# Sixteen-head attention: probabilities split in SBUF and turned by DMA transposes instead of on TensorE

**Trace summary.** One profiled execution on the slowest core, in us unless ns is written; L12 is line 12 of the kernel. 1 busy time (PEld: TensorE's weight loads), 2 busy tenths in 40 slices (PEclk: granted clock), 3 DMA queues, 4 the chain that ended last, 5 costly groups with the idle time before them and its releaser, 6 DMA issues.

```text
span 505.2 us, 9010 instructions
## 1 busy us (share of the span) xinstructions
PE 483.6 (96%) x3333; PEld 328.7 (65%) x3333; DVE 345.6 (68%) x846; ACT 271.3 (54%) x601; POOL 127.7 (25%) x107
## 2 busy tenths in 40 slices
PE   9999999999998899899999999999999999999992
PEld 7666665457664555456545687888888788774551
DVE  4572746987356967567377877878899779774335
ACT  3877852837841336981169246999775444312101
POOL 2855131300002000356036840334201021120003
PEclk9999999999998999999999999999999999999998
DMA  8995634000000100367459840143364003792001
GB/s 294 298 300 104 160 65 94 1 0 3 1 0 1 32 0 2 63 113 138 124 168 163 151 167 1 48 121 85 122 248 198 2 1 119 244 356 115 1 2 42
DMA packets 79003, 52.42 MB, mean 104 GB/s; under 512 B 52464, under 2 KB 74992, under 8 KB 78832
## 3 DMA queue, kind: packets, MB, share of 16 engines
q1 hardware_dynamic: 78528, 51.11, 36.8%
q10 hardware_dynamic: 432, 0.73, 0.4%
HBM read 38.73 MB, written 0.52 MB: 78 GB/s over the span
## 4 chain that ended last, share of the span: by engine, by line
PE 60%; DVE 17%; issue 10%; ACT 5%; POOL 3%; DMA 3%; SPq 1%; DVEq 0%; ACTq 0%; POOLq 0%
PE ps L828 8%; PE ps L810 7%; PE ps L662 7%; PE ps L696 5%; PE ps L1040 3%; PE ps L1069 3%; PE ps L730 3%; PE ps L795 3%; PE ps L698 3%; PE ps L782 2%; PE ps L487 2%; DMA ctx_tr<-in_ctx 2%; DVE mx L1737 2%; PE ps L679 2%; POOL arena L1475 2%
## 5 line engine op out<-in xcount | busy, mean ns | idle before, releaser
L662 PE MATMUL ps<-ctx_tr,qtl 128*128 128x512 f16 x384 | 89.6, 379 | 0.3 <-ACT ctx_tr L1198 0.2
L1221 ACT ACTIVATE arena<-ps 128x512 f32<-128x512 f32 x64 | 37.8, 593 | 52.7 <-PE ps L662 51.4
L662 PEld LDWEIGHTS ps<-ctx_tr,qtl 128*128 128x128 f16 x384 | 36.7, 98 | 41.2 <-issue 1.7
L696 PE MATMUL ps<-ctx_nat,pt 128*128 128x512 f16 x152 | 52.1, 379 | 0.2 <-DMA pt<-arena 0.2
L1475 POOL TENSOR_TENSOR arena<-arena 128x512 f16<-128x512 f32 x32 | 37.8, 1186 | 44.4 <-DVE arena L1760 44.4
L1437 POOL TENSOR_TENSOR rstd<-mv,small 128x2 f32<-128x2 f32 x13 | 9.1, 701 | 156.1 <-DVE mv L1582 152.8
L828 PE MATMUL ps<-arena,ctx_tr 128*128 128x256 f16 x384 | 47.8, 273 | 0.5 <-DVE ctx_tr L1924 0.3
L1206 ACT ACTIVATE arena<-arena,small 128x512 f32<-128x512 f32 x64 | 45.5, 712 | 1.3 <-DVE small L1746 1.1
L1737 DVE TENSOR_REDUCE mx<-arena 128x1 f32<-128x512 f32 x64 | 40.5, 678 | 4.5 <-ACT arena L1221 4.1
L698 PE MATMUL ps<-ctx_nat,pt 128*128 128x256 f16 x152 | 41.4, 273 | 0.0
L828 PEld LDWEIGHTS ps<-arena,ctx_tr 128*128 128x128 f16 x384 | 36.4, 98 | 7.6 <-issue 1.7
(11 more groups left out here) (351 smaller groups left out, 1014.0 us busy)
## 6 DMA issues: line engine op xcount, KB each, us to landing
ctx_nat<-in_w_e SPq DMA_DIRECT2D x8, 1024.0 KB, 10.3
ctx_tr<-in_w_e SPq DMA_DIRECT2D x6, 1024.0 KB, 12.0
work<-in_ctx SPq DMA_DIRECT2D x8, 512.0 KB, 6.5
ctx_tr<-in_ctx SPq DMA_DIRECT2D x8, 512.0 KB, 8.6
work<-in_w_vo SPq DMA_DIRECT2D x8, 512.0 KB, 4.0
ctx_nat<-in_w_l SPq DMA_DIRECT2D x4, 512.0 KB, 4.6
arena<-in_w_e SPq DMA_DIRECT2D x2, 1024.0 KB, 7.3
wts<-in_rows SPq DMA_DIRECT2D x1, 1024.0 KB, 4.6
```

The costliest lines, as they stand in the source:

```text
L662: mm = pe.matmul(ps[:, n % 2, :], qtl[:, qh, d, u * P:(u + 1) * P], CT[:, t0:t0 + KT, kh, d, :], start=(i == 0 and d == 0), stop=(i == 2 a ...
L696: pe.matmul(ps[:, acc, :], pt[:, 0, i * P:(i + 1) * P], CN[:, t].rearrange("p h d -> p (h d)"), start=(c == 0 and i == 0), stop=False, ski ...
L1221: act.activation(S[:, n % SRING, :], ps[:, n % 2, :], ACT.Copy).then_inc(s("score_copied"), 1)
```

**Old kernel.**

| what | us |
|---|---|
| time before, median of 3 runs | 508.22 (507.1 to 509.03) |
| the profiled execution's own time | 507.09 |
| its span in the profile | 505.2 |
| TensorE busy / VectorE busy | 483.6 / 345.6 |
| ScalarE busy / GpSimd busy | 271.3 / 127.7 |

**Computes.**

```python
def _L1_attn_ref(x, Q, K, VO):
    xq = jnp.einsum('btd,hrd->bthr', x, Q)
    xk = jnp.einsum('bud,hrd->buhr', x, K)
    scores = jnp.einsum('bthr,buhr->bthu', xq, xk) / sqrt(dim)
    attn = jax.nn.softmax(scores, axis=3)
    return jnp.einsum('bthu,bud,hde->bte', attn, x, VO)
...
    x = x + _L0_xattn_ref(_layernorm(x, axis=-1), ctx_1024, ctx_1024, ...)
    x = x + _L0_attn_ref(_layernorm(x, axis=-1), ...)
    x = x + _L0_ffn_ref(_layernorm(x, axis=-1), ...)
    x = x + _L1_xattn_ref(_layernorm(x, axis=-1), ctx_1024, ...)
    x = x + _L1_attn_ref(_layernorm(x, axis=-1), L1_attn_Q, L1_attn_K, L1_attn_VO)
    x = x + _L1_ffn_ref(_layernorm(x, axis=-1), ...)
    return x
```

**Patch.** The probabilities are split where they are, in SBUF: `hi5` and `lo5` read the divided fp32 values and write two fp16 halves into `N5` (two places). One DMA transpose per step, of both halves together, turns them into one of four places (`halves5`), and `mix5` waits for that transpose. The 128 turns on TensorE and their PSUM banks fall away. The loads of the `VO` matrices and of the last layer's weights are dealt out between the transposes of the same queue at fixed steps, the first expert weights in pieces of 512 KB. The merged orders of all engines are new; of these long strings the middle lines of ScalarE's are shown. `POOL_FROM` is 32, so that all 32 low halves stay on VectorE. The other stages' operations and the amounts loaded are as before, apart from their order.

```diff
+TURN5 = 4
+POOL_FROM = 32
+WEIGHTS6_AT = 16
+NAT5 = 2
+VO_AT = {2: 3, 3: 5, 4: 7, 5: 9, 6: 11, 7: 13}
+ROWS_AT, W1_AT = 18, 19
...
+def lo_of(i):
+    on_pool = [k for k in range(i + 1) if k >= POOL_FROM]
+    return ("l_pt_lo", i + 1) if i < POOL_FROM else ("l_pt_lo_pool", len(on_pool))
+
+
+def turned5(i):
+    k = i % TURN5
+    return "dma_turned%d" % k, 16 * ((k < 2) * (NG - PE_TURNS) // 2 + (2 * NJ - PE_TILES) // 4 + i // TURN5 + 1)
+
...
-    "2E 2a C a C a E C a 2E C E 2a C 2a E C E C a 8E a 9C E C 2E C E 2C E C 3E 2C 3e 8E 6e r e 3r q 2r q 2r 2p 2A 2p "
-    "2v p 2B p 2A p v N v B 2v N B v 2A 2v N B v A v A N B 3v N 2v 2B N 2A N 2v p v B A N A B 2v B v N 2v A B A N 4v "
+    "E C 3E 2a C a C a E 2C a 8E a 9C E C 2E C E C E C E C 2E 2C e 3E 3e 4E 3e E 2e v e 4r v q v q 4r 2v p 2v 2A 3p "
+    "2B 2p 2A B p 2N v B A p A B N 3v B 2A N B 2v N v B A N A B 2v N v B 2A N B 4v B N 2A N B 2v B 2v N 2A v N v B 2v "
...
+        halves5 = [pt2[:, 0], pt2[:, 1]] + [qtl[:, 0], qtl[:, 1]]
+        N5 = tail[:, 1024:2048].bitcast(F16).rearrange("p (r h u t k) -> p r h u t k", r=NAT5, h=2, u=2, t=2)
...
+        def by_keys(a):
+
+            return a.rearrange("p u t k -> p t u k")
...
-                load_w1(e)
-            for q in range(2, H5 // 2):
-                load_vo(q)
-            sp.wait_ge(s("vo_hi"), H5)
-            sp.wait_ge(s("vo_lo"), H5)
-            sp.dma_start(w6i, w_in).then_inc(s("w6i_in"), 16)
-            for dst, src in ((w6o, w_out), (wgt, w_gate), (b1c, b_e1)):
-                sp.dma_start(dst, src).then_inc(s("w6_in"), 16)
-            for e in range(E6):
-                sp.dma_start(b2r[64 * (e % 2):64 * (e % 2) + 64, e // 2, :], b_e2[e].partition_broadcast(64)).then_inc(s("w6_in"), 16)
-            sp.wait_ge(s("l_proj"), H5)
-            sp.dma_start(work[:, 3072:3600], consts6).then_inc(s("w6_in"), 16)
-            sp.wait_ge(s("l_pv"), H5)
-            sp.dma_start(r6, rows6.partition_broadcast(P)).then_inc(s("w6_in"), 16)
-            for e in range(4):
-                load_w1(e)
+                load_w1(e, 0)
+                load_w1(e, 1)
+
+            for i in range(2 * H5):
+                for q in range(2, H5 // 2):
+                    if VO_AT[q] == i:
+                        load_vo(q)
+                if i == WEIGHTS6_AT:
+                    sp.wait_ge(s("vo_hi"), H5)
+                    sp.wait_ge(s("vo_lo"), H5)
+                    sp.dma_start(w6i, w_in).then_inc(s("w6i_in"), 16)
+                if i == WEIGHTS6_AT + 1:
+                    for dst, src in ((w6o, w_out), (wgt, w_gate), (b1c, b_e1)):
+                        sp.dma_start(dst, src).then_inc(s("w6_in"), 16)
+                for e in range(E6):
+                    if i == WEIGHTS6_AT + 2 + e // 3:
+                        sp.dma_start(b2r[64 * (e % 2):64 * (e % 2) + 64, e // 2, :], b_e2[e].partition_broadcast(64)).then_inc(s("w6_in"), 16)
+                if i == ROWS_AT - 1:
+                    sp.wait_ge(s("l_proj"), H5)
+                    sp.dma_start(work[:, 3072:3600], consts6).then_inc(s("w6_in"), 16)
+                if i in (ROWS_AT, ROWS_AT + 1):
+                    sp.wait_ge(s("l_pv"), H5)
+                    cols = slice(1024 * (i - ROWS_AT), 1024 * (i - ROWS_AT) + 1024)
+                    sp.dma_start(r6[:, cols], rows6[cols].partition_broadcast(P)).then_inc(s("w6_in"), 16)
+                if W1_AT <= i < W1_AT + 8:
+                    load_w1((i - W1_AT) // 2, (i - W1_AT) % 2)
+
+                sp.wait_ge(s(lo_of(i)[0]), lo_of(i)[1])
+                if i >= TURN5:
+                    sp.wait_ge(s("l_pv"), i - TURN5 + 1)
+                sp.dma_start_transpose(halves5[i % TURN5].rearrange("p h (t q) -> p (h t) q", q=P),
+                                       N5[:, i % NAT5].rearrange("p h u t k -> p (h u t k)")).then_inc(s(turned5(i)[0]), 16)
...
-            def turn5(i):
-                pe.wait_ge(s("l_norm"), i + 1)
-                if i >= 2:
-                    pe.wait_ge(s("l_pt_lo"), i - 1)
-                for u in range(2):
-                    for t in range(2):
-                        mm = pe.transpose(ps[:, 2 + i % 2, (2 * u + t) * P:(2 * u + t + 1) * P],
-                                          P5[:, i % 2, t, u * P:(u + 1) * P], ident)
-                mm.then_inc(s("l_pt"), 1)
-
             def mix5(i):
                 b = i // H5
-                pe.wait_ge(s("l_pt_lo"), i + 1)
+                pe.wait_ge(s(turned5(i)[0]), turned5(i)[1])
                 pe.wait_ge(s("l_x_lo"), b + 1)
+                turned = halves5[i % TURN5]
                 if i >= 2:
                     pe.wait_ge(s("l_ot_lo"), i - 1)
                 for d in range(DC):
                     n = 0
                     for u in range(2):
                         pu = slice(u * SEQ, (u + 1) * SEQ)
-                        for xh, pt in ((0, pth), (1, pth), (0, ptl)):
+                        for xh, ph in ((0, 0), (1, 0), (0, 1)):
                             mm = pe.matmul(ps[:, 4 + i % 2, d * SEQ:(d + 1) * SEQ], xl5[b][:, xh, u, d * P:(d + 1) * P],
-                                           pt[:, i % 2, pu], start=(n == 0), stop=(n == 5))
+                                           turned[:, ph, pu], start=(n == 0), stop=(n == 5))
                             n += 1
...
             def exp5(i):
                 act.wait_ge(s("l_max"), 2 * i + 2)
                 if i >= 2:
-                    act.wait_ge(s("l_pt"), i - 1)
+                    act.wait_ge(s(lo_of(i - 2)[0]), lo_of(i - 2)[1])
                 for t in range(2):
                     act.activation(P5[:, i % 2, t, :], ps[:, i % 2, t * SEQ:(t + 1) * SEQ], ACT.Exp, bias=nb5[:, i % 2, t:t + 1],
                                    scale=1.0 / 16, accum_out=l5[:, i % 2, t:t + 1]).then_inc(s("l_exp"), 1)
 
             def hi5(i):
-                act.wait_ge(s("l_pt"), i + 1)
-                if i >= 2:
-                    act.wait_ge(s("l_pv"), i - 1)
-                act.activation(pth[:, i % 2, :], ps[:, 2 + i % 2, :], ACT.Copy).then_inc(s("l_pt_hi"), 1)
+                act.wait_ge(s("l_norm"), i + 1)
+                if i >= NAT5:
+                    act.wait_ge(s(turned5(i - NAT5)[0]), turned5(i - NAT5)[1])
+                act.activation(by_keys(N5[:, i % NAT5, 0]), P5[:, i % 2].rearrange("p t (u k) -> p t u k", u=2), ACT.Copy)\
+                    .then_inc(s("l_pt_hi"), 1)
...
             def lo5(i):
                 dve.wait_ge(s("l_pt_hi"), i + 1)
-                dve.tensor_tensor(ptl[:, i % 2, :], ps[:, 2 + i % 2, :], pth[:, i % 2, :], ALU.subtract)\
-                    .then_inc(s("l_pt_lo"), 1)
+                dve.tensor_tensor(by_keys(N5[:, i % NAT5, 1]), P5[:, i % 2].rearrange("p t (u k) -> p t u k", u=2),
+                                  by_keys(N5[:, i % NAT5, 0]), ALU.subtract).then_inc(s("l_pt_lo"), 1)
```

More of the change, by code:

```diff
@@ L411, in _ @@
             sp.dma_start(byv, b_yv.partition_broadcast(P)).then_inc(s("wyv_in"), 16)
-            load_w1 = lambda e: sp.dma_start(w1[:, e], w_e1[e].rearrange("(c p) f -> p c f", p=P)).then_inc(s("w1_in%d" % (e // 2)), 16)
+            load_w1 = lambda e, c: sp.dma_start(w1[:, e, c], w_e1[e, c * P:(c + 1) * P]).then_inc(s("w1_in%d" % (e // 2)), 16)
             load_w2 = lambda e: sp.dma_start(w2[e], w_e2[e].rearrange("(f p) d -> p f d", p=P)).then_inc(s("w2_in%d" % e), 16)
@@ L469, in _ @@
             sp.wait_ge(s("m_o"), 3)
-            load_w1(6)
-            load_w1(7)
+            for e in range(6, 8):
+                load_w1(e, 0)
+                load_w1(e, 1)
             sp.wait_ge(s("m_pool"), 5)
@@ L852, in all_scores5 @@
                     yield from scores5(i)
[L854 to L857, removed]
             def all_mixes():
@@ L897, in enter_last @@
                 yield
-                pe.wait_ge(s("w6_in"), 16 * 13)
+                pe.wait_ge(s("w6_in"), 16 * 14)
                 for n in range(6):
@@ L1034, in hidden @@
                     pair = (2 * g, 2 * g + 1)
-                    pe.wait_ge(s("w1_in%d" % g), 32)
+                    pe.wait_ge(s("w1_in%d" % g), 64)
                     for f in range(2):
@@ L1110, in _ @@
                   a=chain(linear_attention(1), feed_forward(1), project("y", 1)), e=enter_low_rank(),
-                  r=entry_projections(), q=second_norm(), p=late_projections(), A=all_scores5(), B=all_turns5(), M=all_mixes(),
+                  r=entry_projections(), q=second_norm(), p=late_projections(), A=all_scores5(), M=all_mixes(),
                   N=all_outs(), y=enter_last())
@@ L1502, in biases @@
                 pool.wait_ge(s("xn_turned"), NORM["m", k] + 1)
-                pool.wait_ge(s("w6_in"), 16 * 13)
+                pool.wait_ge(s("w6_in"), 16 * 14)
                 pool.tensor_tensor(x0[:, tiles, :], x0[:, tiles, :], b6o.unsqueeze(1).broadcast_to(w), ALU.add).then_inc(s("x_bo"), 1)
@@ L1522, in latent_side, with late_lows @@
                 yield
```

(16 more changed lines are left out.)

**After the run.** Change in run time: -0.64%.

| | before | after |
|---|---|---|
| median of 8 runs | 508.13 us | 504.71 us |
| ratio after / before | | 0.9936, 95% interval 0.9918 to 0.9954 |
| span of the profiled execution | 505.2 us | 502.5 us |
| TensorE busy | 483.6 us | 470.4 us |
| last product of the cross attention begins | 291.0 us | 289.4 us |

The kernel became 0.64% faster, 3.4 us by the medians. TensorE is busy 13.2 us less in the whole span, but the span is only 2.7 us shorter. Of these 2.7 us, 1.6 are there before the 16-head attention begins.

The account below looks back on a forecast made before the run. The prediction took TensorE to bound the kernel where the change acts. Gains of 4 and 5 us, less 2 us exposed at the end and 1 us of late landings, summed to -6 us: 502.3 us, range 495 to 510.

Parts of the forecast that it names:

- Thirty-two steps without turns take 14.1 us off that path: 16-head attention: TensorE's chain of waits loses four turns per step, 32 x 0.44 = 14.1 us.
- the first half about 4 us and the second about 5: 16-head attention: gain left with ScalarE close behind TensorE until about 360 us, then VectorE: about 4 and 5 us.
- A transpose takes 3.2 us ... four places hide that in the steady state: Between low half and mix: each transpose lands 3.2 us after issue, hidden by four places except at the last step.
- Behind the 512 KB pieces of expert weights a transpose lands later ... about 1 us: Steps with expert-weight loads: transposes land later and ScalarE waits, with only two natural-half places; cost about 1 us.
- The last step has nothing behind it ... 2 us exposed: End of the heads: only the last layer's entry follows the last step, so an estimated 2 us of transpose is exposed.
- The outcome that was given 0.66: Whole kernel: faster by over 0.5%, chance 0.66, against 0.16 for within 0.5% and 0.18 for slower.
- The danger named for the other side: Sixteen loaded steps: chain from maximum through transpose to mix sets the step, some 0.4 us more each; slower had chance 0.18.
- the time of 513 us: Whole kernel: about 513 us if the transpose chain behind the loads sets the step, on top of the exposed end.

Follow-up runs that it names:

- both cures: The changed kernel with four natural places instead of two and the eight expert-weight pieces behind the last transpose; 500.27 us, ratio 0.9856 to the kernel before.

**Why the time fell by 0.64%, and what was right and wrong in the forecast.**

The main cause: 14.1 us of turns left TensorE, but the DMA transposes that took their place gave most of it back as waits. The stretch from the last cross-attention product to the last output product was 145.1 us before and 144.0 us after, and TensorE's idle time between 300 and 430 us rose from 1.1 to 11.2 us. With the transposes taken out, and four places instead of two for the halves that they read, the stretch was 135.9 us, and the whole kernel took 0.9822 of the time before instead of 0.9936.

Part of the gain is not the turns' at all. With the new order of the earlier stages alone in the kernel before, the ratio was 0.9977 (0.9962 to 0.9992): 1.2 us, with an interval from 0.4 to 1.9, of the measured 3.4 us. The two profiles agree: 0.9 us for the order ahead of the heads, 1.1 us in the heads, and 0.7 us that are a fall of the clock in the profile of the kernel before. How the 3.4 us divide is known no closer than that.

- "Thirty-two steps without turns take 14.1 us off that path": right. TensorE is busy 13.2 us less in the whole span.
- "Not all of it comes back, since the next engines stand close behind: the first half about 4 us and the second about 5": right in size for the engines alone. Without the transposes the stretch shrinks by 9.2 us. Taking the first mix of step 16 as the middle, the first half gives 5.3 us and the second 3.9. The reason given, ScalarE in the first half and VectorE in the second, is borne out in part: TensorE then idled 4.5 us instead of 1.1, 2.5 us of them for VectorE's low halves of the mix and 0.7 us for ScalarE, late, at 419 us. In the first half ScalarE was busy 19.91 of 20 us from 330 to 350 us, but no wait of TensorE for it shows there.
- "A transpose takes 3.2 us ... four places hide that in the steady state": this step failed. Four places hide it behind the transpose, where the mix reads; ahead of it the halves have two places, and ScalarE cannot write the next high half until the transpose two steps back has landed. ScalarE waited 17.8 us for that, and since its pieces have a fixed order, exponentials and the splitting of earlier mixes queued up behind. With four places there too, no such wait was left and the stretch fell from 144.0 to 139.9 us (ratio 0.9882). The forecast named the two places, but gave them and the expert weights together 1 us. So the term that was mis-sized is this one.
- "Behind the 512 KB pieces of expert weights a transpose lands later ... about 1 us": the mechanism is right, the term too small. With the eight pieces moved behind the last transpose the median landing went from 3.8 to 3.2 us, the longest from 8.1 to 5.8, and the stretch was 2.7 us shorter, some 2.1 us of it by this edit (ratio 0.9906, 0.9881 to 0.9931, which still overlaps the 0.9918 to 0.9954 of the kernel after). The forecast had nothing in its sum for late landings in the first half, where the VO matrices are loaded; there landings of 4.8 and 6.6 us are seen too, and the first half was 1.1 us longer than before, not 4 us shorter. The one of 6.6 us had a load ahead of it, the one of 4.8 us had none. The VO loads were not moved by themselves, so what they cost is open. Four places and the pieces behind the transposes together gave 5.4 us of the stretch (ratio 0.9856, 0.9823 to 0.9889).
- "The last step has nothing behind it ... 2 us exposed": did not happen. The last products of the heads do not wait for a transpose in the kernel after, and from the last output product to the first expert product it takes 21.8 us in both kernels.
- The sum was -4 - 5 + 2 + 1 = -6 us. Measured in the same terms it is -9.2 for the engines, 8.1 for the transposes and their places instead of 3, and -1.6 us ahead of the heads, which the forecast did not have (0.9 us order, 0.7 us clock in the one profile): -2.7 us between the two profiled spans. That the time still came out within 3 us of the forecast is partly luck: the exposed end that did not come and the order hid part of the one large miss. The outcome that was given 0.66, faster by over 0.5%, came true by the ratio of 0.9936, but its interval (0.9918 to 0.9954) reaches just across that line.
- The danger named for the other side, the chain through the transpose behind the loads setting the step, was the true mechanism. It was priced at 6.4 us on top of the exposed 2 us, and the measured 8.1 us is nearly that sum. What was wrong is the time of 513 us that it was given: it comes out when only 4 of the 9 us gained are kept (508.2 - 4 + 2 + 6.4 = 512.6). With all 9 it is 507.6, and in the measurement the engines' gain of 9.2 us just covered the 8.1.

In this trace, what a load does to a transpose of the same queue depends on which of the two is ahead. The 512 KB loads issued just ahead of the transposes at 332.09, 338.57 and 353.79 us landed 3.63, 2.74 and 3.38 us after these were issued, and the transposes themselves took 4.45, 3.93 and 4.40 us, about 1 us more each. The transpose at 322.43 us had such a load 1.33 us behind it and took 3.11 us, as if alone. The DMA view of the kernel after from 322 to 325 us has the two:

```profile
work<-in_w_vo SPq DMA_DIRECT2D x1, 512.0 KB, 3.8
pt<-ctx_tr SPq DMA_TRANSPOSE x1, 3.1
```

The page "DMA: Bandwidth & Descriptors" of the Trainium skill says, in the section "Issuing engines are not separate DMA queues", that transfers of all issuing engines run on the same 16 DMA engines and interleave with each other. The transposes and the loads here in the 16-head attention were all issued by SyncE, so no run shows the case of several issuing engines.

**What to carry to other kernels.**

When a short computation on the bounding engine is replaced by a DMA, count the places on both sides of it: where the DMA reads, the writer waits for its landing just as the reader does behind it, and a fixed order passes that wait on to all later work. Price the landing from the loaded queue, not from a stretch in which the transposes ran alone, and try a place behind them for bulk loads whose data are wanted much later. Before crediting a gain to the change, measure what the new order does to stages that the change does not touch, and look for falls of the clock that only one of the two profiles has.

**What the runs showed of the hardware.**

- A DMA transpose of 256 KB from SBUF to SBUF landed 3.0 us after its issue at best. The hardware queue's packets took 36.8% of 16 engines' 505.2 us before and 49.1% of 502.5 us after, 60.8 us more with the same bytes from HBM. By this estimate one of the 32 new transposes occupies all 16 engines for 1.9 us in the mean, of the 3.8 us that a step of the heads takes (122.4 us from 311 us to the last output product, for 32 steps).
- Some transposes land late with no load ahead of them. In the four kernels with transposes in the heads, those at 316.1 and 329.3 us (kernel after) and their like took 4.8 to 5.0 us, each with a load 1.33 us behind; the one at 322.4 us, with the same load behind, took 3.1 us in all four. Two transposes without any load took 4.95 and 4.55 us in the kernel with the expert weights behind (5.02 and 4.62 us with four places as well). What the late ones have in common is a 16 KB packet of instructions that started 1.1 to 2.9 us after their issue. Of TensorE's 3.9 us of waits for transposes in the kernel with both cures, 3.0 us are for such transposes. But elsewhere such a packet did no harm (3.09 us for the transpose at 218.30 us of the kernel after), and no run moved these packets, so that they are the cause is not shown.
- TensorE's granted clock fell to 0.50 from 440 to 442 us with four places and the weights behind, which is the lower of its two levels (1.2 GHz), after a stretch from 436 to 440 us in which it was busy 3.75 of 4 us. In the kernel without transposes it fell in the same part of the program (0.57 in the mean from 436 to 440 us, with TensorE busy 3.86 of 4 us). Each time the way from the last output product to the experts grew, from 21.8 to 23.3 and 23.4 us. With four places alone, and TensorE busy 2.75 of 3 us from 439 to 442 us, the clock stayed full. What made the difference is open. The page "TensorE: Matmul & The Clock Gate" of the Trainium skill names the same two levels in its section "Part 1: The HAM clock gate"; the trace agrees, with 0.50 and 1.00 as the only levels that these stretches hold or mix.
